# Expert products in groups of four: 128 contracted rows at once, and the remaining 64 rows of two pairs in the two halves of the array

## The edit

Two pairs become a quad of four experts. The contraction is cut 128 + 64 instead of 96 + 96. A pair's first 128 rows are one full product per side, into a bank of the pair's own; its last 64 rows lie in partitions 0 to 63 for the first pair of a quad and in 64 to 127 for the second, as the normed tokens' last 64 channels do (they are now written to both halves), and are added by four 64-row products, the two pairs alternately. Number and bytes of the weights loaded stay the same, in half as many loads. Tanh, the two products on VectorE and the weighing work on 128x384 in place of 128x192, half as often. A quad takes both pG banks; alone at the end there are three sets of two banks. The work is placed in half steps by a table, and the places of other work in the steps (PE_AT and its like) move by a few slots. At the end the last pieces of the sequence before come behind the output projection of the last one.

```diff
+QUADS = PAIRS // 2
...
-MR = 8
-ER = 8
-GS = 2
-ALONE = 6
-EARLY = 2
-MOE_STEPS = (19, 20, 22, 23, 25, 26, 27, 29, 29, 34, 35, 36, 37, 38, 39, 40, 41, 42, 43, 44, 47, 47, 49, 50, 52, 54, 56,
-             58, 59, 60, 62, 63)
-MOE_LAST = (19, 20, 20, 21, 21, 22, 23, 23, 25, 26, 27, 28, 29, 30, 32, 33, 33, 34, 34, 35, 37, 38, 38, 40, 41, 41, 42,
-            43, 44, 44, 46, 47)
-
-PE_AT = dict(y01=3, y2=5, out_proj=16, h1T=20, router=22, wT=28, embed0=34, embed1=26, hnT=42, in0=45, in1=45, in2=52,
-             in3=40, in4=57, in5=57, x_proj=62, b_proj=63, dt0=64, dt12=70, uT01=85, uT2=87)
-PE_EARLY = dict(embed0=10, embed1=10, hnT=21, in0=22, in1=22, in2=30, in3=30, in4=39, in5=41, x_proj=47, b_proj=49, dt0=53,
+MR = 4
+ER = 4
+ALONE = 3
+EARLY = 1
+MOE_STEPS = (35, 40, 48, 53, 60, 65, 71, 75, 79, 84, 89, 94, 98, 106, 111, 121)
+MOE_LAST = (36, 39, 43, 47, 51, 55, 59, 63, 67, 70, 75, 79, 83, 87, 90, 93)
+QUAD_AT = dict(gu0=0, gu1=1, gu2=2, tanh=4, gate=5, up=5, weigh=6, dn0=8, dn1=5, load=0)
...
+def quad_at(mb, q, piece):
+
+    return 2 * (mb + 1) * STEPS + (MOE_STEPS if mb < NB - 2 else MOE_LAST)[q] + QUAD_AT[piece]
...
-        gu_w = sb("gu_w", [EK, ER, 2, 2, 128])
-        dn_w = sb("dn_w", [128, ER, E])
+        gu_w = sb("gu_w", [128, ER, 6, 128])
+        dn_w = sb("dn_w", [128, ER, 2, E])
         rwb = sb("rwb", [128, 2, 4, T])
-        hm = sb("hm", [128, MR, T])
+        hm = sb("hm", [128, MR, 2, T])
...
-        pX = [bank(f"pX{n}") for n in range(XS)]
-        pG = [bank(f"pG{n}") for n in range(GS)]
-        pYa, pYb, pM, pF = bank("pYa"), bank("pYb"), bank("pM"), bank("pF")
+        pXX, pGG, pYY = (ctx.enter_context(nc.psum_tensor(n, [128, 2, 512], F32)) for n in ("pXX", "pGG", "pYY"))
+        pX, pG = ([q[:, n, :] for n in range(2)] for q in (pXX, pGG))
+        pYa, pYb = pYY[:, 0, :], pYY[:, 1, :]
+        pM, pF = bank("pM"), bank("pF")
         y_sum = [pYa[:, 0:256], pYa[:, 256:512], pYb[:, 0:256]]
...
-        def gate_bank(mb, k):
-            return (pG[0], pG[1], pX[0], pX[1], pYa, pYb)[k % ALONE] if mb == NB - 1 else pG[k % GS]
+        def gate_banks(mb, q):
+            return (pGG, pXX, pYY)[q % ALONE] if mb == NB - 1 else pGG
...
+            def load_gu(qq):
+                if qq >= ER:
+                    sp.wait_ge(s["gu_done"], qq - ER + 1)
+                sp.dma_start(gu_w[:, qq % ER].rearrange("p j c -> p (j c)"),
+                             wgu[:, qq % QUADS, :]).then_inc(s[f"gu_loaded{qq % ER}"], 16)
+
+            def load_dn(qq):
+                if qq >= ER:
+                    sp.wait_ge(s["dn_done"], qq - ER + 1)
+                sp.dma_start(dn_w[:, qq % ER].rearrange("p a e -> p (a e)"),
+                             wd[:, qq % QUADS, :]).then_inc(s[f"dn_loaded{qq % ER}"], 16)
...
-                for k in range(2):
+                for t in range(2):
+                    pe.transpose(pF[:, t * TT:(t + 1) * TT], h1[:, b % 2, t, 0:128], idn[0:TT, 0:TT])
+                for r in range(2):
                     for t in range(2):
-                        mm = pe.transpose(pF[0:EK, k * T + t * TT:k * T + (t + 1) * TT],
-                                          h1[:, b % 2, t, k * EK:(k + 1) * EK], idn[0:TT, 0:TT])
+                        mm = pe.matmul(pF[r * 64:r * 64 + 64, T + t * TT:T + (t + 1) * TT], h1[:, b % 2, t, 128:E],
+                                       idn[0:TT, 0:TT], start=True, stop=True)
                 mm.then_inc(s["h1T_done"], 1)
...
-            def gate_up(mb, k, g):
-                kk = mb * PAIRS + k
-                o = gate_bank(mb, k)
-                if g == 0:
+            def gate_main(mb, q, a):
+                qq = mb * QUADS + q
+                if a == 0:
                     pe.wait_ge(s["h1T_ready"], mb + 1)
-                    pe.wait_ge(s[f"gu_loaded{kk % ER}"], 16 * (kk // ER + 1))
-                    if mb == NB - 1 and k < ALONE:
-                        pe.wait_ge(s["hm2_done"], mb * PAIRS)
+                    pe.wait_ge(s[f"gu_loaded{qq % ER}"], 16 * (qq // ER + 1))
+                    if mb == NB - 1 and q < ALONE:
+                        pe.wait_ge(s["hm2_done"], mb * QUADS)
                     elif mb == NB - 1:
-                        pe.wait_ge(s["hm2_done"], kk - ALONE + 1)
-                    elif kk >= GS:
-                        pe.wait_ge(s["hm2_done"], kk - GS + 1)
-                for c in range(2):
-                    mm = pe.matmul(o[:, g * 256:g * 256 + T], gu_w[:, kk % ER, c, g, :], h1T[:, mb % 2, c, :],
-                                   start=(c == 0), stop=(c == 1))
-                if g == 1:
-                    mm.then_inc(s["gu_done"], 1)
-
-            def down(mb, k):
-                kk = mb * PAIRS + k
-                pe.wait_ge(s[f"dn_loaded{kk % ER}"], 16 * (kk // ER + 1))
-                pe.wait_ge(s["hm_ready"], kk + 1)
-                if k == 0 and mb > 0:
-                    pe.wait_ge(s["sum_taken"], mb)
+                        pe.wait_ge(s["hm2_done"], qq - ALONE + 1)
+                    elif qq > 0:
+                        pe.wait_ge(s["hm2_done"], qq)
+                for g in range(2):
+                    pe.matmul(gate_banks(mb, q)[:, a, g * 256:g * 256 + T], gu_w[:, qq % ER, 2 * a + g, :],
+                              h1T[:, mb % 2, 0, :], start=(g == 0), stop=False, skip_group_check=True)
+
+            def gate_rest(mb, q):
+                qq = mb * QUADS + q
+                for g in range(2):
+                    for a in range(2):
+                        rows = slice(a * 64, a * 64 + 64)
+                        mm = pe.matmul(gate_banks(mb, q)[:, a, g * 256:g * 256 + T], gu_w[rows, qq % ER, 4 + g, :],
+                                       h1T[rows, mb % 2, 1, :], start=False, stop=True, skip_group_check=True)
+                mm.then_inc(s["gu_done"], 1)
+
+            def gate_up(mb, q):
+                gate_main(mb, q, 0)
+                gate_main(mb, q, 1)
+                gate_rest(mb, q)
+
+            def down(mb, q, a):
+                qq = mb * QUADS + q
+                if a == 0:
+                    pe.wait_ge(s[f"dn_loaded{qq % ER}"], 16 * (qq // ER + 1))
+                    pe.wait_ge(s["hm_ready"], qq + 1)
+                    if q == 0 and mb > 0:
+                        pe.wait_ge(s["sum_taken"], mb)
                 for t in range(2):
-                    mm = pe.matmul(pM[0:TT, t * E:(t + 1) * E], hm[:, kk % MR, t * TT:(t + 1) * TT], dn_w[:, kk % ER, :],
-                                   start=(k == 0 and t == 0), stop=(k == PAIRS - 1), skip_group_check=True)
-                mm.then_inc(s["dn_done"], 1)
+                    mm = pe.matmul(pM[0:TT, t * E:(t + 1) * E], hm[:, qq % MR, a, t * TT:(t + 1) * TT],
+                                   dn_w[:, qq % ER, a, :], start=(q == 0 and a == 0 and t == 0),
+                                   stop=(q == QUADS - 1 and a == 1), skip_group_check=True)
+                if a == 1:
+                    mm.then_inc(s["dn_done"], 1)
+
+            def gate_ups(mb):
+                for q in range(QUADS):
+                    for a in range(2):
+                        yield quad_at(mb, q, ("gu0", "gu1")[a])
+                        gate_main(mb, q, a)
+                    yield quad_at(mb, q, "gu2")
+                    gate_rest(mb, q)
+
+            def downs(mb):
+                for q in range(QUADS):
+                    for a in range(2):
+                        yield quad_at(mb, q, ("dn0", "dn1")[a])
+                        down(mb, q, a)
...
-            down(NB - 2, PAIRS - 1)
             pe.wait_ge(s["rwT_ready"], NB - 1)
             out_proj(NB - 1, (0, 1))
-            Background(tail(NB - 1)).rest()
-            for k in range(EARLY, ALONE):
-                gate_up(NB - 1, k, 0)
-                gate_up(NB - 1, k, 1)
-            for k in range(PAIRS):
-                down(NB - 1, k)
-                if k + ALONE < PAIRS:
-                    gate_up(NB - 1, k + ALONE, 0)
-                    gate_up(NB - 1, k + ALONE, 1)
+            last = Background(tail(NB - 1))
+            last.upto(PE_AT["out_proj"])
+            for w in moe[NB - 2]:
+                w.rest()
+            last.rest()
+            for q in range(EARLY, ALONE):
+                gate_up(NB - 1, q)
+            for q in range(QUADS):
+                down(NB - 1, q, 0)
+                down(NB - 1, q, 1)
+                if q + ALONE < QUADS:
+                    gate_up(NB - 1, q + ALONE)
...
-            def gate_tanh(mb, k):
-                kk = mb * PAIRS + k
-                act.wait_ge(s["gu_done"], kk + 1)
-                if kk >= MR:
-                    act.wait_ge(s["dn_done"], kk - MR + 1)
-                act.activation(hm[:, kk % MR, :], gate_bank(mb, k)[:, 0:T], ACT.Tanh, scale=0.5).then_inc(s["g_tanh"], 1)
+            def gate_tanhs(mb):
+                for q in range(QUADS):
+                    yield quad_at(mb, q, "tanh")
+                    qq = mb * QUADS + q
```

(164 more changed lines are left out.)

29 lines of the change are left out of this document (5 added, 24 removed).

## What the kernel has to compute

```python
def step(acc, inp):
    wg, wu, wd, w = inp                       # 192x64, 192x64, 64x192, one weight per token
    hmid = jax.nn.silu(x @ wg) * (x @ wu)
    return (acc + w[:, None] * (hmid @ wd), None)
out, _ = lax.scan(step, jnp.zeros_like(x), (w_gate, w_up, w_down, rw.T))
```

## Where the time went without the edit

| | before |
|---|---|
| median of 3 runs | 709.76 us (709.45 to 712.61) |
| the profiled execution's own time / its span | 710.16 / 708.3 us |
| PE busy (matmuls) | 655.3 us, 93% |
| PEld busy (weight loads) | 619.4 us, 87% |
| DVE busy | 530.6 us, 75% |
| ACT busy | 492.3 us, 70% |
| POOL busy | 503.7 us, 71% |
| share of PE in the chain that ended last | 53% (ACT 18%, DVE 18%, issue 9%) |
| gate and up products into pG (L646) | 864 records, 173.1 us busy |
| down products (L658) | 512 records, 103.3 us busy |
| granted TensorE clock, mean | 0.983 of full speed |

### Its profile

The page is one execution under the profiler, slowest core; times in us unless marked ns, Lnnn a source line. Parts: engine busy times, 40 slices in busy tenths (PEclk is TensorE's granted clock), DMA queues, the critical chain, the costliest instruction groups (busy, mean ns, idle before and its releaser), DMA issues.

```text
span 708.3 us, 14433 instructions
## 1 busy us (share of the span) xinstructions
PE 655.3 (93%) x4724; PEld 619.4 (87%) x4724; DVE 530.6 (75%) x953; ACT 492.3 (70%) x1334; POOL 503.7 (71%) x437
## 2 busy tenths in 40 slices
PE   8789899889889999999999999999989999998996
PEld 8679888788769988889998988899989999998996
DVE  3788868788898879977898789878967766734332
ACT  2589659579999687789698787788868766412111
POOL 0158776579999777788899687888987878723332
PEclk9999999899999999999999999999999999999998
DMA  8401103111124434444174325443086554305771
GB/s 233 148 25 66 46 1 93 45 45 54 48 70 131 134 101 125 141 134 134 58 195 140 113 92 141 144 135 115 21 247 170 147 154 114 115 23 145 209 203 50
DMA packets 50963, 79.86 MB, mean 113 GB/s; under 512 B 7197, under 2 KB 26090, under 8 KB 50890
## 3 DMA queue, kind: packets, MB, share of 16 engines
q1 hardware_dynamic: 49696, 78.59, 37.9%
q10 hardware_dynamic: 1194, 0.35, 0.3%
HBM read 77.93 MB, written 0.98 MB: 111 GB/s over the span
## 4 chain that ended last, share of the span: by engine, by line
PE 53%; ACT 18%; DVE 18%; issue 9%; POOL 1%; DVEq 0%; ACTq 0%; POOLq 0%
PE pG L646 13%; ACT da L862 10%; DVE hs L1086 9%; PE pM L658 8%; PE pX L590 6%; ACT dT L875 4%; PE pX L584 4%; PE pYa L606 3%; PE pYb L606 2%; PE pX L592 2%; PE pX L646 2%; DVE pF L1030 2%; PE pX L586 2%; PE pYa L608 2%; PE pF L521 2%
## 5 line engine op out<-in xcount | busy, mean ns | idle before, releaser
L1219 POOL TENSOR_TENSOR hc<-hs,cb 128x768 f32<-128x768 f32 x192 | 349.8, 1828 | 99.2 <-DVE hs L1086 50.5
L1086 DVE TENSOR_TENSOR_SCAN hs<-da,pX 128x384 f32<-128x384 f32 x384 | 352.7, 944 | 57.9 <-PE pX L592 20.8
L862 ACT ACTIVATE da<-dt,aneg 128x191 f32<-128x191 f32 x768 | 282.1, 446 | 0.0
L646 PE MATMUL pG<-h1T,gu_w 96*128 96x192 f32 x864 | 173.1, 328 | 0.0
L646 PEld LDWEIGHTS pG<-h1T,gu_w 96*128 96x128 f32 x864 | 138.3, 191 | 0.5 <-issue 0.5
L590 PE MATMUL pX<-idn,dT 128*128 128x128 f32 x576 | 113.0, 278 | 16.4 <-DVE hs L1086 14.0
L1230 POOL TENSOR_TENSOR hm<-hm,rwb 128x192 f32<-128x192 f32 x128 | 75.9, 597 | 53.9 <-DVE hm L1096 27.6
L658 PE MATMUL pM<-dn_w,hm 128*96 128x192 f32 x512 | 103.3, 328 | 4.8 <-issue 2.3
L875 ACT ACTIVATE dT<-uT,bt 128x384 f32<-128x384 f32 x192 | 106.9, 607 | 0.8 <-PE pX L586 0.6
L590 PEld LDWEIGHTS pX<-idn,dT 128*128 128x128 f32 x576 | 72.9, 141 | 36.7 <-issue 22.3
L606 PE MATMUL pYa<-idn,hc 128*128 128x128 f32 x512 | 102.5, 282 | 0.8 <-POOL hc L1219 0.4
(11 more groups left out here) (174 smaller groups left out, 737.5 us busy)
## 6 DMA issues: line engine op xcount, KB each, us to landing
gu_w<-wgu SPq DMA_DIRECT2D x128, 192.0 KB, 3.8
cb<-c_dram SPq DMA_DIRECT2D x64, 384.0 KB, 4.2
dn_w<-wd SPq DMA_DIRECT2D x128, 96.0 KB, 2.3
rwb<-rw_dram SPq DMA_DIRECT2D x64, 192.0 KB, 3.8
xb<-x SPq DMA_DIRECT2D x4, 192.0 KB, 3.2
inw<-in_w SPq DMA_DIRECT2D x1, 576.0 KB, 4.9
out<-outb SPq DMA_DIRECT2D x4, 144.0 KB, 3.3
outw<-out_w SPq DMA_DIRECT2D x1, 288.0 KB, 6.2
```

What stands on the lines that cost most here:

```text
L646: mm = pe.matmul(o[:, g * 256:g * 256 + T], gu_w[:, kk % ER, c, g, :], h1T[:, mb % 2, c, :], start=(c == 0), stop=(c == 1))
L862: act.activation(da[:, v % DA, a * T + 1:(a + 1) * T], dt[:, b % 2, c, 1:T], ACT.Exp, scale=aneg[:, c, n:n + 1]).then_inc(s["da_ready"], 1)
L1086: dve.tensor_tensor_scan(hs[:, v % HS, at], da[:, v % DA, at], pX[(2 * v + e) % XS][:, 0:2 * T], 0.0, ALU.mult, ALU.add).then_inc(s["scan_ ...
L1219: pool.tensor_tensor(hc[:, v % HC].rearrange("p e t a -> p e a t"), hs[:, v % HS].rearrange("p (e a t) -> p e a t", e=2, a=2), cb[:, G % C ...
```

## A guess before measuring

TensorE was taken to bound the kernel where the experts run. Savings of 5.9 us behind the scan, 11.9 us beside it and 2 us from other engines' longer instructions gave 709.8 - 19.8 = 690 us, range 675 to 706.

## Timing with the edit

Change in run time: +0.62%.

The changed kernel took 714.28 us (median of 20 runs, 710.72 to 719.73) against 710.28 us before (20 runs, 707.67 to 714.41): a ratio of 1.0062, 95% interval 1.0043 to 1.0081. It is slower by about 4 us, where 20 us less were forecast.

The account below looks back on a forecast made before the run.

Parts of the forecast that it names:

- two thirds beside the scan: Beside the scan, 48 quads free 17.8 us of TensorE; with other engines over 80% busy, 11.9 us was counted.
- the missing third: Beside the scan, the uncounted part of TensorE's 17.8 us freed; lost double buffering was included there, without its own size.
- The saving of the 64-row products: In the experts' gate and up products, 64-row records paired in array halves: 0.37 us saved per two pairs, 5.9 behind scan.
- The change between full and half array: On TensorE around the 64-row records: no cost in the sum; in the slower case 165 ns, twice a quad, 21 us.
- That TensorE bounds the scan's stretch: Where experts run beside the scan, TensorE is busy 95.33 of 100 us, no other engine above 84.
- The strongest way to the other side: In the experts' products, halves don't overlap and mode changes drain: 15.8 us more, about 725 us; slower given 0.10.
- the floor: In the 64-row products, weight load limits each record to 118 ns, so eight take 0.94 us.

Follow-up runs that it names:

- control: The changed kernel with the scan's output sums from the second sequence on sent to the experts' bank, freeing two banks without using them: 718.93 us, ratio 1.0108.

## Afterwards

### Why the prediction was wrong

The forecast was 690 us, from 0.37 us saved on each group of four experts, in full behind the scan and at two thirds beside it. The kernel took 714.28 us, 0.6% more than before.

**The main cause.** The change takes both gate banks for one group of four, where two pairs had used them in turn. Beside the scan TensorE, which works in order, now stands before a group's first products until VectorE has read the group before: 14 waits, 17.7 us in all, none of which was there. The scan's own inputs stand behind them. With a second set of banks given back, and nothing else changed against its control, those waits were gone and the kernel fell from 718.93 to 697.65 us: one set of banks costs 21.3 us there, more than the 13.4 us by which the kernel with two sets beats the one before. (To free the banks, control and two sets both leave out the scan's output sums from the second sequence on; the control ran 1.1% over the kernel before and the change 0.6%, so from the change itself to two sets it is about 17 us.) The kernel before, with its second bank taken away, took 756.18 us for 708.87.

**The step that failed** is "Lost double buffering, both banks being one quad's, I count as part of the missing third". Of the 17.8 us that TensorE was to save beside the scan the forecast counted two thirds, 11.9 us; the lost turns had to fit into the other 5.9 us, and cost 21.3 us. The mechanism was seen and its size not worked out. The change's own table could have warned: it puts VectorE's products of a group 5 half steps (halves of a scan step) behind the group's first TensorE product, and four groups of the third sequence only 3 half steps behind the one before. At each of these four TensorE stood 1.9 us. With the groups of the third sequence 4 to 5 half steps apart the waits fell to 11.4 us and the kernel to 708.76 us.

**The saving of the 64-row products**, two at a time in the two halves of the array, was nearly right. They overlap: eight 64-row records took 0.85 us (forecast 0.94), not the 1.30 us of one after the other. The change between full and half array, which the forecast's sum put at nothing and its rival at 165 ns twice for each group, shows as 0.17 us for both. A row of the kernel before shows as much: four records of 13 rows among full ones took 0.84 us, where four full ones take 0.65. So a group saved 0.28 us, not 0.37: an estimate of 4.5 us behind the scan for a forecast of 5.9, of which 3.1 us show between VectorE's first product of the last experts and the end (63.05 us for 66.14). The Trainium skill, "TensorEngine Tiling (Array Packing)", Key Properties, says that tiles work in parallel and that a change of mode drains; the 0.85 us and the 0.17 us agree with both.

**That TensorE bounds the scan's stretch** held in the main: with two sets the kernel was 13.4 us faster than before (697.65 for 711.07), two thirds of the 19.8 us forecast, and inside the range of the forecast. Not all of TensorE's time came off the kernel: in the profiled executions it was busy for 20.8 us less (655.3 and 634.5 us), the span was 14.7 us shorter, and its waits for VectorE's scan rose from 22.3 to 29.0 us. The forecast's share of two thirds for the time beside the scan was a guess, and no run tested it by itself.

**The strongest way to the other side** named the right side with the wrong reason: drains of an array without overlap, 725 us. The halves did overlap; the loss was in the banks.

**The hand-off** from the end of the last scan to the routing, 22.7 us for 14.3, is not the main cause. With the third sequence's groups 8 half steps earlier it went back to 14.9 us, and the kernel took 725.29 us: the last scan had grown by 15 us. It isn't only a sign of the banks either: with two sets it was still 18.9 us, in a kernel faster than before.

**The granted clock** is a small part of the price. With two sets it differed between executions: at a mean of 0.99 the kernel took 695.5 us, at 0.98 it took 699.8, while with one set it took 716.8 and 719.8 at 0.98. That the clock falls because of these waits is read from where it falls in some places, and was not tried by itself; one of the two longest waits had no fall behind it.

### What to carry to other kernels

When a change makes one unit of work take all buffers that two units used in turn, price the lost turn before the saved work: from the unit's first write to its last read, against the distance to the next unit's first write, on the engine that stands in order. What stands behind that wait pays too, here the scan, and if the engine that stands is TensorE, look at its granted clock as well. A delay that shows at a hand-off may have been made earlier: move the work and see whether the time goes or only changes place.

### What the runs showed of the hardware

Row halves work for float32 products: four products of 64 rows and 192 columns, alternating between the halves and two banks, took 0.85 us for eight records where full records take 163 ns each. That is 5.2 full spacings, not the 4 of a perfect overlap; whether the two records of one product keep each other from overlapping was not tried. Loading 128 stationary columns in a small product had suggested 118 ns a record as the floor; half-height tiles went at 106 ns, so that floor does not carry over to them. Full records just ahead of them and just behind took 0.09 and 0.08 us longer for eight than the 1.30 us that eight take elsewhere.

Two stands of 1.9 us on TensorE, 6 us apart, were followed by 3.3 us at a granted clock of 0.55, between stretches at 1.00. One stand of 3.29 us, up to 271.76 us, was followed by 3.4 us at 0.50, from 272.9 us; another of 3.29 us, up to 428.43 us, by none: from 305 to 590 us the granted clock was 1.00.
